# Expert blocks of 256 token slots in place of 128, in a mixture-of-experts stage

## The chip, the cores and the metric

The kernel runs on one core of one Trainium2 chip. The time is device microseconds of that core. Before the change it is 2695.69 us, the median of 3 runs (2694.17 to 2695.85).

## What is computed

The program is a two-layer decoder on an input of 2 x 1024 tokens with 256 features (two Mamba mixers, self-attention, cross-attention, a coupling net). The change is inside one stage, the mixture of experts that ends the self-attention block of layer 0. For its 2048 tokens it computes

```
probs = jax.nn.softmax(xf @ w_gate, axis=-1)
top_w, top_i = jax.lax.top_k(probs, TOP_K)
top_w = top_w / top_w.sum(-1, keepdims=True)
...
for e in range(E):
    gate_e = jnp.sum(jnp.where(top_i == e, top_w, 0.0), axis=-1)
    he = jax.nn.gelu(xf @ w1[e] + b1[e])
    out = out + gate_e[:, None] * (he @ w2[e] + b2[e])
```

with 8 experts (`E`), 2 of them for each token (`TOP_K`), 256 features (`D`) and 1024 hidden units (`F`), all in float32.

## The kernel before, in words

The function `experts` computes each token only for its two experts. There are 2 x 2048 = 4096 pairs of token and expert. They are sorted by expert into blocks of `NSL` = 128 slots. One block belongs to one expert, and an expert whose pairs don't fill its last block leaves slots of it empty. How many pairs each expert gets is only known at run time, so the program is written for the worst case: `NB` = (4096 + 8 x 127) // 128 = 39 blocks, 4992 slots. Every block is computed in full, empty slots too.

Ahead of the blocks stands the routing: gate logits and softmax, the rank of each expert for each token, and a running count that gives each pair its slot. From the counts, VectorE works out the expert of each block (`size_cmp`, `block_cmp`, `owner`). The map from slot to token is turned around by 32 small matmuls (L2221) of two one-hot matrices, `low_hot` and `high_hot`; the second has 3 x `NR` columns, where `NR` is the number of groups of 128 slots (39). Out of it come `token` (which row to fetch) and `target` (where to put the result).

Then the blocks run, each through five steps:

- GpSimd fetches the token rows with an indirect DMA (`gather`, L2465) into one of `XR` = 4 buffers `xs`. It later writes the results with another one (`scatter`, L2472).
- TensorE transposes the rows (`turn`, L2233), and VectorE copies them from PSUM to `xt` (`keep_columns`, L2385).
- TensorE multiplies by `w1` (`first`, L2244): 8 groups of 128 hidden units x 2 halves of the features, so 16 matmuls. The stationary operand is a 128x128 piece of `w1`, and the moving one has as many columns as the block has slots.
- ScalarE applies bias and Gelu to each of the 8 groups (L2452) and writes `hidden`.
- TensorE multiplies by `w2` (`second`, L2258): for each 128 slots 8 matmuls, with a 128x128 piece of `hidden` stationary and 256 columns of `w2` moving. VectorE copies the result to `ys` (`keep_rows`, L2392).

A float32 matmul of the program gives two records in the trace, a transpose gives one. The order on TensorE is fixed by hand: `turn(0)`, `turn(1)`, `first(0)`, and then for each block b `first(b + 1)`, `turn(b + 2)`, `second(b)`. The weights of a block, about 1 MB for each of `w1` (issued by SyncE, L2172) and `w2` (issued by ScalarE, L2427), go into one of `WR` = 3 buffers. The load of `w1` for block b + 3 is issued when the Gelus of block b are done, that of `w2` for block b + 2 when `second(b - 1)` is done. After the last scatter, the results are read back (L2164), weighted and added.

Of the kernel before, what the change touches and what calls it, by code (L numbers as in the profile page):

```python
# [1467 lines left out]
E = 8  # L1468
# [602 lines left out]

NSL = 128
HS = NSL // P
SIZES = T // NSL
WR = 3
NB = (2 * T + E * (NSL - 1)) // NSL
W1ROW = KD * F + FB
W2ROW = FB * D
NR = NB * NSL // P
XR = 4  # L2080


def experts(core, consts, h, res, x, routing, loaded):
# [5 lines left out]
    with core.scope() as s:  # L2089
# [30 lines left out]
        ys = s.sb("ys", [P, 2, HS, D])  # L2120
# [4 lines left out]
        up = banks[:, 0:4, :].rearrange("p b (f t) -> p b f t", f=CH // NSL)[:, :, 0:2, :]  # L2125
        turned = banks[:, 4:6, :].rearrange("p b (f t) -> p (b f) t", f=2)
# [18 lines left out]
        owner_ready, token_ready, target_ready = s.sem("owner_ready"), s.sem("token_ready"), s.sem("target_ready")  # L2145
        w1_loaded = [s.sem(f"w1_loaded{n}") for n in range(WR)]
        w2_loaded = [s.sem(f"w2_loaded{n}") for n in range(WR)]
        xs_loaded = [s.gather_sem(f"xs_loaded{n}") for n in range(XR)]
# [10 lines left out]
        def load_results(engine, n):  # L2159

            for parity in range(2):
                engine.wait_ge(ys_stored[parity], (NB + 1 - parity) // 2 * 16 * HS)
            for c in range(NCH):
                engine.dma_start(rows_in[:, n, 4 * c:4 * c + 4, :],  # L2164
                                 ys_d[n * T + c * CH:n * T + (c + 1) * CH, :].rearrange("(t p) d -> p t d", p=P))\
                      .then_inc(rows_loaded[c], 16)

        @block.sync
        def _(sp):
            def load_first(b):  # L2170
                e = sp.value_load(owner[0:1, b:b + 1], min_val=0, max_val=E - 1)
                sp.dma_start(w1[:, b % WR, :], dram["moe_w1"][bass.ds(e, 1), :, :].rearrange("e p w -> (e p) w"))\  # L2172
                  .then_inc(w1_loaded[b % WR], 16)
# [12 lines left out]

        @block.tensor
        def _(pe):
# [38 lines left out]
            def turn(b):  # L2227
                pe.wait_ge(xs_loaded[b % XR], (b // XR + 1) * 16 * HS)
                if b >= 2:
                    pe.wait_ge(xt_ready, b - 1)  # L2230
                for k in range(KD):
                    for half in range(HS):
                        mm = pe.transpose(xs_t[:, b % 2, k * NSL + half * P:k * NSL + (half + 1) * P],  # L2233
                                          xs[:, b % XR, half, k * P:(k + 1) * P], consts["ident"][:])
                mm.then_inc(xs_turned, 1)

            def first(b):
                pe.wait_ge(xt_ready, b + 1)
                pe.wait_ge(w1_loaded[b % WR], (b // WR + 1) * 16)
                for f in range(FB):  # L2240
                    if b and f % 2 == 0:
                        pe.wait_ge(hidden_ready, (b - 1) * FB + f + 2)
                    for k in range(KD):
                        mm = pe.matmul(up[:, f // 2, f % 2, :], w1[:, b % WR, k * F + f * P:k * F + (f + 1) * P], xt[:, b % 2, k, :],  # L2244
                                       start=(k == 0), stop=(k == KD - 1))
                    if f % 2:
                        mm.then_inc(up_ready, 1)

            def second(b):
                pe.wait_ge(w2_loaded[b % WR], (b // WR + 1) * 16)  # L2250
                pe.wait_ge(hidden_ready, (b + 1) * FB)
                if b >= 2:
                    pe.wait_ge(ys_ready, b - 1)
                elif b:
                    pe.wait_ge(target_ready, 1)
                for half in range(HS):
                    for f in range(FB):
                        mm = pe.matmul(down[:, b % 2, half * D:(half + 1) * D],  # L2258
                                       hidden[:, b % 2, f, half * P:(half + 1) * P],
                                       w2[:, b % WR, f * D:(f + 1) * D],  # L2260
                                       start=(f == 0), stop=(f == FB - 1))
                mm.then_inc(down_ready, 1)
# [33 lines left out]
        def _(dve):  # L2296
# [20 lines left out]
            for i in range(E):  # L2317
# [3 lines left out]
                if i + 1 < E:  # L2321
# [12 lines left out]
            by_tile = running.rearrange("p (e t) -> p e t", e=E)  # L2334
            dve.tensor_tensor(size_cmp[:], by_tile[:, :, NT - 1:NT].to_broadcast([P, E, SIZES]),
                              sizes[:].unsqueeze(1).to_broadcast([P, E, SIZES]), ALU.is_gt)
            flat_slot = slot[:].rearrange("p e t -> p (e t)")
# [43 lines left out]
            def keep_columns(b):  # L2381
                dve.wait_ge(xs_turned, b + 1)
                if b >= 2:
                    dve.wait_ge(up_ready, (b - 1) * (FB // 2))
                dve.tensor_copy(xt[:, b % 2, :, :], xs_t[:, b % 2, 0:KD * NSL].rearrange("p (k t) -> p k t", k=KD))\  # L2385
                   .then_inc(xt_ready, 1)

            def keep_rows(b):
                dve.wait_ge(down_ready, b + 1)
                if b >= 2:  # L2390
                    dve.wait_ge(ys_stored[b % 2], b // 2 * 16 * HS)
                dve.tensor_copy(ys[:, b % 2, :, :], down[:, b % 2, 0:HS * D].rearrange("p (s d) -> p s d", s=HS))\  # L2392
                   .then_inc(ys_ready, 1)
# [30 lines left out]
        def _(act):  # L2424
            def load_second(b):
                e = act.value_load(owner[0:1, b:b + 1], min_val=0, max_val=E - 1)
                act.dma_start(w2[:, b % WR, :], dram["moe_w2"][bass.ds(e, 1), :, :].rearrange("e p w -> (e p) w"))\  # L2427
                  .then_inc(w2_loaded[b % WR], 16)

# [11 lines left out]
            act.wait_ge(owner_ready, 1)  # L2441
            for b in range(WR):
                load_second(b)
            act.wait_ge(high_ready, 1)
            act.activation(high_hot[:, :, 1, :], high_hot[:, :, 0, :], ACT.Copy, scale=part[:, 0:1]).then_inc(high_done, 1)
            for b in range(NB):
                for f in range(FB):
                    if f % 2 == 0:
                        act.wait_ge(up_ready, b * (FB // 2) + f // 2 + 1)
                    if f == 0 and b >= 2:  # L2450
                        act.wait_ge(down_ready, b - 1)
                    act.activation(hidden[:, b % 2, f, :], up[:, f // 2, f % 2, :], ACT.Gelu_apprx_tanh,  # L2452
                                   bias=w1[:, b % WR, KD * F + f:KD * F + f + 1]).then_inc(hidden_ready, 1)
                if 1 <= b < NB + 1 - WR:
                    act.wait_ge(down_ready, b)
                    load_second(b - 1 + WR)
            load_results(act, 1)

        @block.gpsimd
        def _(pool):  # L2460
            def gather(b):
                if b >= XR:
                    pool.wait_ge(xs_turned, b - XR + 1)
                for half in range(HS):
                    pool.indirect_dma_start(out=xs[:, b % XR, half, :], out_offset=None, in_=ht_d,  # L2465
                                            in_offset=bass.IndirectOffsetOnAxis(ap=token[:, HS * b + half:HS * b + half + 1], axis=0))\
                        .then_inc(xs_loaded[b % XR], 16)

            def scatter(b):
                pool.wait_ge(ys_ready, b + 1)  # L2470
                for half in range(HS):
                    pool.indirect_dma_start(out=ys_d,  # L2472
                                            out_offset=bass.IndirectOffsetOnAxis(ap=target[:, HS * b + half:HS * b + half + 1], axis=0),
                                            in_=ys[:, b % 2, half, :], in_offset=None).then_inc(ys_stored[b % 2], 16)
# [255 lines left out]
def layout(i):  # L2730
# [126 lines left out]
```

## Time and profile before

| | |
|---|---|
| median of 3 runs | 2695.69 us |
| the profiled execution | 2695.85 us |
| its span, first to last instruction | 2694.0 us |
| mean granted TensorE clock | 0.957 |
| TensorE matmul busy | 2361.3 us, 88% |
| VectorE busy | 1870.9 us, 69% |
| ScalarE busy | 1339.3 us, 50% |
| GpSimd busy | 1543.2 us, 57% |
| moved by DMA | 239.03 MB, 89 GB/s on average |

The shares are averages over stages with different limits, so they say little about one stage. The blocks run from about 1596 to 1881 us of the span. In the profile's row of 40 slices, each 67 us long, this stretch shows 329, 327 and 329 GB/s of DMA traffic, the highest of the program.

### The profile page before, as it was taken

How to read it: one execution, taken by the hardware profiler on the slowest of the kernel's cores; microseconds unless marked ns; L12 is line 12 of the kernel's file. 1: busy time of each engine (PE TensorE's matmuls, PEld its weight loads, DVE VectorE, ACT ScalarE, POOL GpSimd, SP SyncE). 2: the span in 40 equal slices, each digit the busy share in tenths (PEclk: the TensorE clock that was granted, in tenths of full speed). 3: DMA queues.
4: the chain of work that ended last, by engine and by line, in shares of the span. 5: the costliest groups of instructions: out<-in, count | busy, mean ns of one | idle time of the engine just before them, and what ended most of it. 6: DMA issues, size and time to landing. Idle time of an engine off the chain costs nothing. (4 is left out here: it accounts for less than half of the span.)

```text
span 2694.0 us, 28358 instructions
## 1 busy us (share of the span) xinstructions
PE 2361.3 (88%) x8874; PEld 1077.4 (40%) x8874; DVE 1870.9 (69%) x2587; ACT 1339.3 (50%) x2213; POOL 1543.2 (57%) x1356
## 2 busy tenths in 40 slices
PE   7989899898988778888999769999889989688878
PEld 3323333333333223343433349998433333223322
DVE  2999999999999983347777241111379999994334
ACT  4556565655656443444666423332266556453333
POOL 2999999999999971150000112222179999992010
PEclk9999999999999999999999979999789999999989
DMA  4030412303031100043121059996332130300000
GB/s 179 25 125 1 143 52 84 133 10 125 1 125 52 74 0 24 19 123 63 38 39 25 6 188 329 327 329 233 105 126 79 48 125 1 125 1 22 1 9 32
DMA packets 70204, 239.03 MB, mean 89 GB/s; under 512 B 15819, under 2 KB 35799, under 8 KB 47399
## 3 DMA queue, kind: packets, MB, share of 16 engines
q1 hardware_dynamic: 58292, 183.90, 20.3%
q10 hardware_dynamic: 8018, 43.09, 4.6%
q0 software_dynamic: 3744, 10.23, 1.0%
q8 instruction: 71, 1.16, 0.2%
q14 instruction: 79, 0.64, 0.1%
HBM read 220.60 MB, written 16.38 MB: 88 GB/s over the span
## 5 line engine op out<-in xcount | busy, mean ns | idle before, releaser
L896 POOL TENSOR_TENSOR s_dbu<-s_dx,s_bc 128x512 f32<-128x512 f32 x768 | 968.6, 1290 | 26.4 <-DVE s_psum L564 24.8
L480 PE MATMUL s_psum<-s_hc,ident 128*128 128x512 f32 x1536 | 831.1, 634 | 151.9 <-DVE s_hc L584 131.2
L759 ACT ACTIVATE s_psum<-s_dt,s_a_neg 128x512 f32<-128x512 f32 x768 | 521.7, 688 | 576.9 <-DVE s_hc L584 576.0
L480 PEld LDWEIGHTS s_psum<-s_hc,ident 128*128 128x128 f32 x1536 | 263.8, 193 | 657.7 <-DVE s_hc L584 413.8
L584 DVE TENSOR_TENSOR s_hc<-s_psum,s_bc 128x512 f32<-128x512 f32 x624 | 419.8, 673 | 0.4 <-issue 0.4
L564 DVE TENSOR_TENSOR_SCAN s_psum<-s_psum,s_state,s_dbu 128x512 f32<-128x512 f32 x312 | 394.6, 1277 | 11.4 <-POOL s_dbu L896 6.7
L564 DVE TENSOR_TENSOR_SCAN s_psum<-s_psum,s_dbu 128x512 f32<-128x512 f32 x312 | 381.4, 1223 | 14.9 <-POOL s_dbu L896 12.5
L2015 ACT ACTIVATE s_probs<-s_banks 128x512 f32<-128x512 f32 (+3 forms) x384 | 169.6, 495 | 117.1 <-PE s_banks L1724 85.8
L2452 ACT ACTIVATE s_hidden<-s_banks,s_w 128x128 f32<-128x128 f32 x312 | 97.6, 364 | 194.3 <-PE s_banks L2244 192.5
L163 POOL TENSOR_TENSOR s_pair<-s_res 128x512 f32<-128x512 f32 x4 | 5.1, 1280 | 328.5 <-issue 327.1
L907 POOL TENSOR_TENSOR s_hc<-s_hs,s_bc 128x512 f32<-128x512 f32 x144 | 183.6, 1275 | 14.6 <-DVE s_hs L564 14.6
L432 PE MATMUL s_psum<-s_pad,s_taps 128*128 128x512 f32 x384 | 191.2, 592 | 0.0
L1856 DVE TENSOR_REDUCE s_umax<-s_banks 128x1 f32<-128x512 f32 (+3 forms) x256 | 137.1, 584 | 45.0 <-PE s_banks L1688 24.4
L2472 POOL DMA_INDIRECT moe_out_rows<-s_ys,s_target x39 | 38.6, 989 | 203.1 <-DVE s_ys L2392 203.1
L2244 PEld LDWEIGHTS s_banks<-s_xt,s_w 128*128 128x128 f32 x1248 | 147.4, 194 | 2.5 <-DVE s_xt L2385 0.6
L2244 PE MATMUL s_banks<-s_xt,s_w 128*128 128x128 f32 x1248 | 147.7, 277 | 0.2 <-DVE s_xt L2385 0.2
L1685 PE MATMUL s_banks<-s_stack_k,s_stack_q 96*128 96x512 bf16 (+3 forms) x384 | 127.4, 334 | 20.5 <-DVE s_umax L1856 11.9
L2258 PE MATMUL s_banks<-s_w,s_hidden 128*128 128x256 f32 x624 | 141.0, 379 | 0.0
L1721 PE MATMUL s_banks<-s_stack_q,s_stack_k 99*128 99x512 bf16 (+3 forms) x384 | 124.6, 331 | 4.0 <-ACT s_probs L2015 2.3
L2258 PEld LDWEIGHTS s_banks<-s_w,s_hidden 128*128 128x128 f32 x624 | 115.6, 190 | 14.2
L422 PE MATMUL s_psum<-s_xn,s_w_in 128*128 128x512 f32 x192 | 100.0, 626 | 13.3 <-ACT s_pad L680 10.5
L2385 DVE COPY s_xt<-s_banks 128x256 f32<-128x256 f32 x39 | 16.5, 425 | 135.9 <-PE s_banks L2233 135.9
(325 smaller groups left out, 3272.6 us busy)
## 6 DMA issues: line engine op xcount, KB each, us to landing
s_bc<-fwd_rows SPq DMA_DIRECT2D x64, 1024.0 KB, 4.7
s_w<-in_moe_w SPq DMA_DIRECT2D x39, 1028.0 KB, 5.9
s_w<-in_moe_w ACTq DMA_DIRECT2D x39, 1024.0 KB, 6.8
s_bc<-m_rows SPq DMA_DIRECT2D x32, 1024.0 KB, 4.7
qk_parts<-s_parts SPq DMA_DIRECT2D x48, 128.0 KB, 1.9
s_stack_q<-qk_parts SPq DMA_DIRECT2D x96, 64.0 KB, 2.4
s_stack_k<-qk_parts SPq DMA_DIRECT2D x48, 128.0 KB, 4.4
x<-in_xT SPq DMA_DIRECT2D x4, 512.0 KB, 6.7
```

Source lines behind the costliest of these rows:

```text
L432: mm = pe.matmul(bank(w), taps[:, m * TAPS + j, :], pad[:, m, j:j + CH], start=(j == 0), stop=(j == TAPS - 1))
L480: pe.matmul(psum[:, SCANS + block_no % 2, :], consts["ident"][:], hc[:, unit % PRODUCTS, :], start=(n == 0), stop=(n == NS - 1)).then_inc( ...
L564: dve.tensor_tensor_scan(hs[:] if LENT[i] else h, h, dbu[:, unit % TERMS, :], begin, ALU.mult, ALU.add)\
L584: dve.tensor_tensor(hc[:, unit % PRODUCTS, :], psum[:, unit % SCANS, :], bc[:, 2 * n + 1, :], ALU.mult)\
L759: act.activation(psum[:, unit % SCANS, :], dt[:, g % 2, i // NS, :], ACT.Exp, scale=a_neg[CHUNKS[g][0]][:, i:i + 1]).then_inc(decay_ready, 1)
L896: pool.tensor_tensor(dbu[:, unit % TERMS, :], dx[:, g % 2, i // NS, :], bc[:, 2 * n, :], ALU.mult)\
L907: pool.tensor_tensor(hc[:, unit % PRODUCTS, :], hs[:], bc[:, 2 * (i % NS) + 1, :], ALU.mult)\
L1685: mm = pe.matmul(bank[:, 0:w], stack_q[0:STACK, q % SLOTS, t // 4, j, t % 4 * P:(t % 4 + 1) * P], stack_k[0:STACK, q % SLOTS, j, half * CH ...
L1856: dve.tensor_reduce(to, banks[:, i % 2, 0:w], AX.X, ALU.max).then_inc(max_read, 1)
L2015: act.activation(probs[:, u % 2 * HH + j, 0:w], banks[:, WEIGHT_BANKS[i % len(WEIGHT_BANKS)], 0:w], ACT.Exp)\
L2244: mm = pe.matmul(up[:, f // 2, f % 2, :], w1[:, b % WR, k * F + f * P:k * F + (f + 1) * P], xt[:, b % 2, k, :], start=(k == 0), stop=(k == ...
L2258: mm = pe.matmul(down[:, b % 2, half * D:(half + 1) * D], hidden[:, b % 2, f, half * P:(half + 1) * P], w2[:, b % WR, f * D:(f + 1) * D], ...
```

## The change

The block has 256 slots. The number of blocks falls to (4096 + 8 x 255) // 256 = 23, and the number of slots that are computed rises to 5888. In each block `turn`, `gather` and `scatter` do everything twice, once for each half of 128 slots. `first` keeps its 16 matmuls with 256 moving columns each, a Gelu has 256 columns, and `second` has 16 matmuls. `w1` and `w2` have two buffers in place of three, and `xs` has three in place of four (each twice as large). `NR` becomes 46. The core of the diff:

```
-NSL = 128
-HS = NSL // P
-SIZES = T // NSL
-WR = 3
+NSL = 256
 NB = (2 * T + E * (NSL - 1)) // NSL
 NR = NB * NSL // P
-XR = 4
+XR = 3
...
-        w1 = s.sb("w1", [P, WR, W1ROW])
-        w2 = s.sb("w2", [P, WR, W2ROW])
+        w1 = s.sb("w1", [P, 2, W1ROW])
+        w2 = s.sb("w2", [P, 2, W2ROW])
-        size_cmp = s.sb("size_cmp", [P, E, SIZES])
+        size_cmp = s.sb("size_cmp", [P, E, E])
-        xs = s.sb("xs", [P, XR, HS, D])
+        xs = s.sb("xs", [P, XR, 2, D])
...
             sp.wait_ge(owner_ready, 1)
-            for b in range(WR):
+            for b in range(2):
                 load_first(b)
-            for b in range(NB - WR):
+            for b in range(NB - 2):
                 sp.wait_ge(hidden_ready, (b + 1) * FB)
-                load_first(b + WR)
+                load_first(b + 2)
...
                 for k in range(KD):
-                    for half in range(HS):
+                    for half in range(2):
                         mm = pe.transpose(...)
...
-                        mm = pe.matmul(up[:, f // 2, f % 2, :], w1[:, b % WR, ...], xt[:, b % 2, k, :],
+                        mm = pe.matmul(up[:, f, :], w1[:, b % 2, ...], xt[:, b % 2, k, :],
                                        start=(k == 0), stop=(k == KD - 1))
...
-                for half in range(HS):
+                for half in range(2):
                     for f in range(FB):
                         mm = pe.matmul(down[:, b % 2, half * D:(half + 1) * D], ...)
...
-                if 1 <= b < NB + 1 - WR:
+                if 1 <= b < NB - 1:
                     act.wait_ge(down_ready, b)
-                    load_second(b - 1 + WR)
+                    load_second(b + 1)
```

TensorE's instructions from the end of the routing on, before. `s_high_hot` is the one-hot matrix, `s_xs` the fetched rows, `s_xt` the transposed ones, and `s_w` stands for `w1` and `w2`:

```order
L2221 MATMUL s_banks<-s_high_hot,s_low_hot 128x117 x32
L2233 MATMUL s_banks<-ident,s_xs 128x128 x4
L2244 MATMUL s_banks<-s_xt,s_w 128x128 x32
L2233 MATMUL s_banks<-ident,s_xs 128x128 x2
L2258 MATMUL s_banks<-s_w,s_hidden 128x256 x8
L2244 MATMUL s_banks<-s_xt,s_w 128x128 x16
L2233 MATMUL s_banks<-ident,s_xs 128x128 x2
L2258 MATMUL s_banks<-s_w,s_hidden 128x256 x8
```

The same place after (line numbers fall by 3):

```order
L2218 MATMUL s_banks<-s_high_hot,s_low_hot 128x138 x32
L2230 MATMUL s_banks<-ident,s_xs 128x128 x8
L2241 MATMUL s_banks<-s_xt,s_w 128x256 x32
L2230 MATMUL s_banks<-ident,s_xs 128x128 x4
L2255 MATMUL s_banks<-s_w,s_hidden 128x256 x16
L2241 MATMUL s_banks<-s_xt,s_w 128x256 x16
L2230 MATMUL s_banks<-ident,s_xs 128x128 x4
L2255 MATMUL s_banks<-s_w,s_hidden 128x256 x16
```

The sequence is the same. A block has twice the transposes, twice the matmuls of `second`, and the same number in `first` with twice the columns.

GpSimd at the start of the blocks, before; `moe_in_rows` is the DRAM tensor of the token rows, `moe_out_rows` that of the results:

```order
L2477 TENSOR_TENSOR s_high_hot<-s_high_hot,s_iota 128x32x39
L2465 DMA s_xs<-moe_in_rows,s_token 128x256 x5
L2472 DMA moe_out_rows<-s_ys,s_target 9088x256
L2465 DMA s_xs<-moe_in_rows,s_token 128x256
L2472 DMA moe_out_rows<-s_ys,s_target 9088x256
```

And after:

```order
L2474 TENSOR_TENSOR s_high_hot<-s_high_hot,s_iota 128x32x46
L2462 DMA s_xs<-moe_in_rows,s_token 128x256 x8
L2469 DMA moe_out_rows<-s_ys,s_target 9984x256 x2
L2462 DMA s_xs<-moe_in_rows,s_token 128x256 x2
L2469 DMA moe_out_rows<-s_ys,s_target 9984x256 x2
```

Each fetch and each write of a block is now two DMAs, one behind the other on GpSimd, and the one-hot product ahead of them is wider (32 x 46 elements in place of 32 x 39).

## Rows read from the trace of the kernel before

**Rows 1.** Busy time by stretch of the blocks, all instructions; the first row names the columns.

```profile
core 0: us, PE busy (x) PEld busy (x) DVE busy (x) ACT busy (x) POOL busy (x), PEclk, DMA share, GB/s
1650.00:1700.00 50.00, 50.00 (x348) 47.19 (x347) 5.52 (x13) 16.92 (x55) 13.73 (x14) 1.00 0.93 328
```

**Rows 2.** Waits, 1595 to 1885 us: who for whom, us in total, times, longest.

```profile
ACT s_hidden L2452 <- PE s_banks L2244: 192.5, 118, 15.7
PE s_banks L2233 <- DMA s_xs<-moe_in_rows,s_token: 7.4, 1, 7.4
```

**Rows 3.** Timeline, PE, one block: start us, us, engine, line, xcount, [idle before].

```profile
1707.04 0.38 PE L2233 MATMUL s_banks<-ident,s_xs 128*128 128x128 f32 x2
1707.26 3.62 PE L2258 MATMUL s_banks<-s_w,s_hidden 128*128 128x256 f32 x16
1710.71 3.73 PE L2244 MATMUL s_banks<-s_xt,s_w 128*128 128x128 f32 x32
1714.28 0.27 PE L2233 MATMUL s_banks<-ident,s_xs 128*128 128x128 f32 x1
```

**Rows 4.** Single lines, whole trace: xcount, ns min/median/max, first and last start.

```profile
L2244 PE MATMUL s_banks<-s_xt,s_w x1248: 272/275/582, 1596.3 to 1873.6; 128*128 128x128 f32 x179
L2258 PE MATMUL s_banks<-s_w,s_hidden x624: 379/379/382, 1605.8 to 1880.4; 128*128 128x256 f32 x156
L2233 PE MATMUL s_banks<-ident,s_xs x78: 272/273/448, 1595.0 to 1866.5; 128*128 128x128 f32 x78
```

**Rows 5.** Groups by form, 1610 to 1867 us: xcount | busy us, mean ns | idle before.

```profile
L2244 PEld LDWEIGHTS s_banks<-s_xt,s_w 128*128 128x128 f32 x1146 | 133.6, 192 | 1.8
L2452 ACT ACTIVATE s_hidden<-s_banks,s_w 128x128 f32<-128x128 f32 x288 | 90.0, 364 | 170.8 <-PE s_banks L2244 169.1
L2472 POOL DMA_INDIRECT moe_out_rows<-s_ys,s_target x36 | 35.6, 990 | 188.3 <-DVE s_ys L2392 188.3
L2385 DVE COPY s_xt<-s_banks 128x256 f32<-128x256 f32 x36 | 15.3, 425 | 121.1 <-PE s_banks L2233 121.1
```

**Rows 6.** The page's groups, ScalarE, 512 columns.

```profile
L759 ACT ACTIVATE s_psum<-s_dt,s_a_neg 128x512 f32<-128x512 f32 x768 | 521.7, 688 | 576.9 <-DVE s_hc L584 576.0
```

**Rows 7.** Line L2172, the loads of w1, whole trace.

```profile
DMA to landing us min/median/max: 4.6/5.9/15.6
```

**Rows 8.** Timeline of the start: one-hot products, gathers, first transposes and matmuls.

```profile
1578.51 1.46 DVE L2359 TENSOR_TENSOR s_high_hot<-s_iota,s_high 128x1248 bf16<-128x1248 f32 x1
1580.05 3.20 POOL L2477 TENSOR_TENSOR s_high_hot<-s_high_hot,s_iota 128x1248 bf16<-128x1248 bf16 x1 [35.27 <-DVE s_high_hot L2359]
1589.65 1.18 POOL L2465 DMA_INDIRECT s_xs<-moe_in_rows,s_token  x1 [6.40 <-DVE s_token L2370]
...
1593.64 0.95 POOL L2465 DMA_INDIRECT s_xs<-moe_in_rows,s_token  x1 [0.30 <-issue]
...
1595.00 1.09 PE L2233 MATMUL s_banks<-ident,s_xs 128*128 128x128 f32 x4 [7.38 <-DMA s_xs<-moe_in_rows,s_token]
1596.25 9.52 PE L2244 MATMUL s_banks<-s_xt,s_w 128*128 128x128 f32 x64 [0.16 <-DVE s_xt L2385]
```

**Rows 9.** Line L2465, the first five gathers, 1585 to 1598 us.

```profile
DMA to landing us min/median/max: 2.7/3.1/5.2
```

**Rows 10.** Busy time by stretch at the start; columns as in rows 1.

```profile
1592.00:1594.00 2.00, 0.00 (x0) 0.00 (x0) 0.00 (x0) 0.00 (x0) 1.39 (x3) 0.50 0.98 398
1598.00:1600.00 2.00, 2.00 (x11) 2.00 (x11) 0.00 (x0) 0.63 (x2) 0.00 (x0) 0.50 0.24 66
1602.00:1604.00 2.00, 2.00 (x20) 2.00 (x20) 0.00 (x0) 1.25 (x4) 0.00 (x0) 1.00 0.00 0
```

**Rows 11.** Timeline of the end: last copy, last scatter, the loads of the results.

```profile
1880.78 0.42 DVE L2392 COPY s_ys<-s_banks 128x256 f32<-128x256 f32 x1 [3.03 <-PE s_banks L2258]
...
1881.48 0.97 POOL L2472 DMA_INDIRECT moe_out_rows<-s_ys,s_target  x1 [2.48 <-DVE s_ys L2392]
...
1883.94 2.56 SPq L2164 DMA_DIRECT2D s_rows_in<-moe_out_rows  x4
```

More of the change, by code:

```diff
@@ L2124, in experts @@
         banks = s.psum("banks", [P, 8, CH])
-        up = banks[:, 0:4, :].rearrange("p b (f t) -> p b f t", f=CH // NSL)[:, :, 0:2, :]
+        up = banks[:, 0:4, :].rearrange("p b (f t) -> p (b f) t", f=2)
         turned = banks[:, 4:6, :].rearrange("p b (f t) -> p (b f) t", f=2)
@@ L2145, in experts @@
         owner_ready, token_ready, target_ready = s.sem("owner_ready"), s.sem("token_ready"), s.sem("target_ready")
-        w1_loaded = [s.sem(f"w1_loaded{n}") for n in range(WR)]
-        w2_loaded = [s.sem(f"w2_loaded{n}") for n in range(WR)]
+        w1_loaded = [s.sem("w1_loaded0"), s.sem("w1_loaded1")]
+        w2_loaded = [s.sem("w2_loaded0"), s.sem("w2_loaded1")]
         xs_loaded = [s.gather_sem(f"xs_loaded{n}") for n in range(XR)]
@@ L2161, in load_results @@
             for parity in range(2):
-                engine.wait_ge(ys_stored[parity], (NB + 1 - parity) // 2 * 16 * HS)
+                engine.wait_ge(ys_stored[parity], (NB + 1 - parity) // 2 * 32)
             for c in range(NCH):
@@ L2171, in load_first @@
                 e = sp.value_load(owner[0:1, b:b + 1], min_val=0, max_val=E - 1)
-                sp.dma_start(w1[:, b % WR, :], dram["moe_w1"][bass.ds(e, 1), :, :].rearrange("e p w -> (e p) w"))\
-                  .then_inc(w1_loaded[b % WR], 16)
+                sp.dma_start(w1[:, b % 2, :], dram["moe_w1"][bass.ds(e, 1), :, :].rearrange("e p w -> (e p) w"))\
+                  .then_inc(w1_loaded[b % 2], 16)
             for c in range(NCH):
@@ L2227, in turn @@
             def turn(b):
-                pe.wait_ge(xs_loaded[b % XR], (b // XR + 1) * 16 * HS)
+                pe.wait_ge(xs_loaded[b % XR], (b // XR + 1) * 32)
                 if b >= 2:
@@ L2238, in first @@
                 pe.wait_ge(xt_ready, b + 1)
-                pe.wait_ge(w1_loaded[b % WR], (b // WR + 1) * 16)
+                pe.wait_ge(w1_loaded[b % 2], (b // 2 + 1) * 16)
                 for f in range(FB):
@@ L2243, in first @@
                     for k in range(KD):
-                        mm = pe.matmul(up[:, f // 2, f % 2, :], w1[:, b % WR, k * F + f * P:k * F + (f + 1) * P], xt[:, b % 2, k, :],
+                        mm = pe.matmul(up[:, f, :], w1[:, b % 2, k * F + f * P:k * F + (f + 1) * P], xt[:, b % 2, k, :],
                                        start=(k == 0), stop=(k == KD - 1))
@@ L2249, in second @@
             def second(b):
-                pe.wait_ge(w2_loaded[b % WR], (b // WR + 1) * 16)
+                pe.wait_ge(w2_loaded[b % 2], (b // 2 + 1) * 16)
                 pe.wait_ge(hidden_ready, (b + 1) * FB)
@@ L2259, in second @@
                                        hidden[:, b % 2, f, half * P:(half + 1) * P],
-                                       w2[:, b % WR, f * D:(f + 1) * D],
+                                       w2[:, b % 2, f * D:(f + 1) * D],
                                        start=(f == 0), stop=(f == FB - 1))
@@ L2334, in _ @@
             by_tile = running.rearrange("p (e t) -> p e t", e=E)
-            dve.tensor_tensor(size_cmp[:], by_tile[:, :, NT - 1:NT].to_broadcast([P, E, SIZES]),
-                              sizes[:].unsqueeze(1).to_broadcast([P, E, SIZES]), ALU.is_gt)
+            dve.tensor_tensor(size_cmp[:], by_tile[:, :, NT - 1:NT].to_broadcast([P, E, E]),
+                              sizes[:].unsqueeze(1).to_broadcast([P, E, E]), ALU.is_gt)
             flat_slot = slot[:].rearrange("p e t -> p (e t)")
@@ L2384, in keep_columns @@
                     dve.wait_ge(up_ready, (b - 1) * (FB // 2))
-                dve.tensor_copy(xt[:, b % 2, :, :], xs_t[:, b % 2, 0:KD * NSL].rearrange("p (k t) -> p k t", k=KD))\
+                dve.tensor_copy(xt[:, b % 2, :, :], xs_t[:, b % 2, :].rearrange("p (k t) -> p k t", k=KD))\
                    .then_inc(xt_ready, 1)
@@ L2390, in keep_rows @@
                 if b >= 2:
-                    dve.wait_ge(ys_stored[b % 2], b // 2 * 16 * HS)
-                dve.tensor_copy(ys[:, b % 2, :, :], down[:, b % 2, 0:HS * D].rearrange("p (s d) -> p s d", s=HS))\
+                    dve.wait_ge(ys_stored[b % 2], b // 2 * 32)
+                dve.tensor_copy(ys[:, b % 2, :, :], down[:, b % 2, :].rearrange("p (s d) -> p s d", s=2))\
                    .then_inc(ys_ready, 1)
@@ L2426, in load_second @@
                 e = act.value_load(owner[0:1, b:b + 1], min_val=0, max_val=E - 1)
-                act.dma_start(w2[:, b % WR, :], dram["moe_w2"][bass.ds(e, 1), :, :].rearrange("e p w -> (e p) w"))\
-                  .then_inc(w2_loaded[b % WR], 16)
+                act.dma_start(w2[:, b % 2, :], dram["moe_w2"][bass.ds(e, 1), :, :].rearrange("e p w -> (e p) w"))\
+                  .then_inc(w2_loaded[b % 2], 16)
             for c in range(NCH):
@@ L2441, in _ @@
             act.wait_ge(owner_ready, 1)
-            for b in range(WR):
+            for b in range(2):
                 load_second(b)
@@ L2451, in _ @@
                         act.wait_ge(down_ready, b - 1)
-                    act.activation(hidden[:, b % 2, f, :], up[:, f // 2, f % 2, :], ACT.Gelu_apprx_tanh,
-                                   bias=w1[:, b % WR, KD * F + f:KD * F + f + 1]).then_inc(hidden_ready, 1)
-                if 1 <= b < NB + 1 - WR:
+                    act.activation(hidden[:, b % 2, f, :], up[:, f, :], ACT.Gelu_apprx_tanh,
+                                   bias=w1[:, b % 2, KD * F + f:KD * F + f + 1]).then_inc(hidden_ready, 1)
+                if 1 <= b < NB - 1:
                     act.wait_ge(down_ready, b)
-                    load_second(b - 1 + WR)
+                    load_second(b + 1)
             load_results(act, 1)
@@ L2463, in gather @@
                     pool.wait_ge(xs_turned, b - XR + 1)
-                for half in range(HS):
+                for half in range(2):
                     pool.indirect_dma_start(out=xs[:, b % XR, half, :], out_offset=None, in_=ht_d,
-                                            in_offset=bass.IndirectOffsetOnAxis(ap=token[:, HS * b + half:HS * b + half + 1], axis=0))\
+                                            in_offset=bass.IndirectOffsetOnAxis(ap=token[:, 2 * b + half:2 * b + half + 1], axis=0))\
                         .then_inc(xs_loaded[b % XR], 16)
@@ L2470, in scatter @@
                 pool.wait_ge(ys_ready, b + 1)
-                for half in range(HS):
+                for half in range(2):
                     pool.indirect_dma_start(out=ys_d,
-                                            out_offset=bass.IndirectOffsetOnAxis(ap=target[:, HS * b + half:HS * b + half + 1], axis=0),
+                                            out_offset=bass.IndirectOffsetOnAxis(ap=target[:, 2 * b + half:2 * b + half + 1], axis=0),
                                             in_=ys[:, b % 2, half, :], in_offset=None).then_inc(ys_stored[b % 2], 16)
@@ L2760, in layout @@
     a["moe_again"] = np.broadcast_to(np.where(first, np.float32(0), np.float32(1)), (P, E * B * QT))
-    a["moe_sizes"] = np.broadcast_to(np.arange(SIZES, dtype=np.float32) * NSL, (P, SIZES))
+    a["moe_sizes"] = np.broadcast_to(np.arange(E, dtype=np.float32) * NSL, (P, E))
     a["moe_order"] = np.broadcast_to(np.arange(NB, dtype=np.float32), (P, NB))
```

2 lines of the change are left out of this document (1 added, 1 removed).

## The prediction

> **What bounds the kernel now.** The page's averages don't decide this, so I first looked at the stretch of the blocks alone. Its busy times show TensorE busy for 50.00 of 50.00 us at the full clock (granted 1.00, the 2.4 GHz level), while the DMA engines are at 0.93 of their share and 328 GB/s; VectorE, ScalarE and GpSimd are below 17 us each [rows 1]. So two resources are candidates, and the next view is who waits for whom. Over all 39 blocks TensorE waits for a DMA once, 7.4 us before its first transpose, and never for a weight load; ScalarE waits 192.5 us for TensorE [rows 2]. A stream bound by DMA would show TensorE idle ahead of `first` or `second`. The bound is TensorE, and what it does per block sets the stage.
>
> The timeline of one block gives the price of each step as the distance between starts (a group's own length has the tail of its last matmul in it) [rows 3]. The 2 transposes take 1707.26 - 1707.04 = 0.22 us, `second` 1710.71 - 1707.26 = 3.45 us, `first` 1714.28 - 1710.71 = 3.57 us. A block takes 7.24 us. Per record this is 3.57 / 32 = 111.6 ns with 128 moving columns and 3.45 / 16 = 215.6 ns with 256. The counts of records in the whole trace, 1248, 624 and 78, are 39 times 32, 16 and 2 [rows 4]. Check: 39 x 7.24 = 282.4 us, less 0.4 for the two transposes ahead of `first(0)`, is 282.0; the trace has 1880.78 - 1596.25 = 284.5 from the first matmul of `first(0)` to the copy behind the last `second` [rows 8, 11]. The 2.5 us between them are the start at half clock: the granted clock is 0.50 until about 1600 us and 1.00 at 1602 [rows 10].
>
> **The blocks after the change.** `first` has 32 records of 256 columns with a 128x128 float32 piece stationary. That is the very form that `second` runs now, 215.6 ns each: 32 x 0.2156 = 6.90 us. `second` has 32 records in place of 16: 6.90 us. There are 4 transposes: 0.44 us. Together 14.24 us for 256 slots, against 2 x 7.24 = 14.48 for the same slots before. So per slot nearly nothing is won (0.24 us in 14.48, the small fixed part of the 128-column records), but there are more slots: 23 x 14.24 = 327.5 us against 282.4. That is +45.1 us. The two transposes ahead of the loop are counted twice as long and belong to the start: -0.4. Term of the blocks: **+44.7 us**. Its cause is padding. Every block is computed in full, and the worst case grows from 4992 to 5888 slots, by 18%.
>
> The fewer weight loads (23 in place of 39 pairs, 32 MB less) are hidden now and stay hidden. I count them as 0.
>
> **What must stay hidden.** ScalarE: a Gelu of 128 columns takes 364 ns, an activation of 512 columns 688 ns [rows 5, 6]; 8 of 256 columns are between 2.9 and 5.5 us of 14.24. VectorE: two copies of 512 columns, each at most twice 425 ns. GpSimd: four indirect DMAs of about 1.3 us from start to start, 5.3 us [rows 5, 8]. Each of them has less load per microsecond than before or about the same.
>
> The third weight buffer goes. The load of `w1` for block b + 2 is issued when the Gelus of block b end, about 1 us into what follows `first(b)`. Before `first(b + 2)` TensorE still has `turn`, `second`, `first`, `turn` and `second`: 3 x 6.90 + 0.88 = 21.6 us, so 20 us are left. At the very start this is `first(1)`, `turn` and `second(0)`, 14.2 us, so 13 us. A load lands after 5.9 us in the median; the 15.6 us of the slowest belong to the start, where six loads share the queues [rows 7]. `w2` has about the same 21 us. Two buffers are enough: 0, and a few us for one late load in the start as upper end.
>
> **The start.** The one-hot products widen from 1248 to 1472 elements: 224 x 1.46 / 1248 = +0.26 us on VectorE and 224 x 3.20 / 1248 = +0.57 us on GpSimd [rows 8], one after the other, and both before the matmuls of L2221. The comparisons for owner and size get 2 x 64 + 2 x 128 = 384 elements narrower, -0.45 at VectorE's rate of 1.17 ns per element. The 32 matmuls with 138 in place of 117 columns add 0.1. Sum +0.5, between 0 and 0.8.
>
> Then the gathers. TensorE needs `turn(0)` and `turn(1)` before `first(0)`. Now these are the first two gathers, and after the change the first four. The fourth is issued 1593.64 - 1589.65 = 3.99 us behind the first [rows 8]. The DMA engines are at 0.98 with the six weight loads there [rows 10], and the first gather needs 5.2 us to land; the least loaded one takes 2.7, the median of five is 3.1 [rows 9]. With four weight loads in place of six, 4.2 MB and not 6.3 at about 400 GB/s, the queues are empty some 5 us earlier, at the first gather. So I take 2.9 us for the fourth. Then four transposes of `turn(1)` at half clock, 0.9 us. `first(0)` starts at 1589.65 + 0.5 + 3.99 + 2.9 + 0.9 = 1597.9, against 1596.25 [rows 8]: **+1.7 us**, between +0.8 and +4.3 (a landing of 5.2 us and wide products of +0.8). The time at half clock I leave at 2.5 us; TensorE now has a gap between the two `turn`s, and that may move it by 1 us either way.
>
> **The end.** The last copy is twice as wide (0.42 us for 256 columns, so 0.27 to 0.42 more), and the last scatter is two DMAs in a row, 1.27 us more. Results are read 2.46 us after the scatter's issue, at 1883.94 [rows 11], and then all goes on as before: **+1.5 us**, between 1.2 and 3.
>
> **The sum**: 44.7 + 1.7 + 1.5 = 47.9 us, on the profiled execution's own 2695.85 us (span 2694.0 and 1.85 around it): 2743.8 us. The median of the runs is 0.16 below that execution, which doesn't matter here.
>
> A rule to weigh against it: the trace has a record with twice the columns at 1.93 times the price [rows 3]. The Trainium skill, page "TensorE: Matmul & The Clock Gate", section "Back-to-back issue gap", says of pairs of weight load and matmul that 128 columns sustain about 81 ns each and 512 only about 131. By that, 256 columns would be at some 98 ns, 1.2 times the price of 128, and wider blocks would be a gain. In this kernel's float32 stream the trace disagrees: 215.6 against 111.6 ns.
>
> **Rivals.**
>
> - **The weight load sets the pace of `first`**, and the columns are free. For it: the load engine is busy 133.6 us of 257 for these records alone, that is 1146 loads at 117 ns, hardly above the matmuls' 111.6 [rows 5]. Then `first` stays at 3.57 us for 256 columns, a block takes 10.91, the stage 23 x 10.91 = 250.9, and with start and end the change is -28.7: 2667 us. It decides in favour of the change from a `first` of 4.8 us, or 150 ns a record. Against it: `second` loads pieces of the same shape and type, with 256 columns moving, and pays 215.6 ns. Chance 2%.
> - **Twice the columns cost only 1.2 times the price in `first` alone**: `first` 4.3 us, a block 11.65, the stage 268, in all -12: 2684 us. This is what the skill's rule gives for these records. The same row speaks against it. Chance 1%.
> - **DMA sets the pace.** A block moves 328 GB/s x 7.24 us = 2.4 MB now. After, it would be two weight loads and twice the rows, 2.6 MB, 8.0 us, and the stage 184 us: about 2600 us. For it: 0.93 of the DMA share. Against it: TensorE has no idle time in the blocks. Chance 1%.
> - **Two weight buffers are too few**, each load late by 1 us: +23, 2767 us. It needs a landing of over 20 us, and none takes that. Chance 1%. That one of the first loads or gathers is late is a milder case, +3 to +6, 2747 to 2750 us. Chance 7%.
>
> **How the numbers follow.** The forecast has 88%, by its own range from 2740 to 2748. The case of a late start takes the range up to 2750. The block term rests on a row of exactly the form that comes, so 0.5% on it is +-1.6 us. I give 2738 to 2750. A measurement of this kernel can tell 0.2%, about 5.4 us, from no change. The three cases that make the kernel faster hold 4%, a result within 0.2% would need several terms to miss at once, 1% out of the forecast's share, and slower has 95%.
>
> **What would show it.** In the profile after: 736 records each of `first` and `second`, both with 256 columns and about 379 ns long, the steps 6.90, 6.90 and 0.44 us apart; TensorE still without idle time in the blocks, DMA at some 180 GB/s (2.6 MB in 14.24 us); `first(0)` some 1.7 us later; and the last copy about 330 us behind it. The prediction is wrong if the records of `first` are closer than 215 ns, if TensorE waits for `w1` or `w2`, or if the granted clock falls below 1.00 in the blocks.

## The result and the profile after

The changed kernel takes 2743.43 us, the median of 4 runs (2740.24 to 2744.16), against 2695.12 us beside it (2694.17 to 2695.85): a ratio of 1.0171 with a 95% interval of 1.0155 to 1.0186. It is 48.3 us slower. The forecast was 2743.8.

The profiled execution took 2750.91 us (span 2748.8), 7 us above the median; where these 7 us lie comes below. TensorE, one block in the timeline (start us, us, engine, line, form, xcount), answering to [rows 3]:

```profile
1703.20 0.60 PE L2230 MATMUL s_banks<-ident,s_xs 128*128 128x128 f32 x4
1703.64 7.07 PE L2255 MATMUL s_banks<-s_w,s_hidden 128*128 128x256 f32 x32
1710.55 7.07 PE L2241 MATMUL s_banks<-s_xt,s_w 128*128 128x256 f32 x32
1717.45 0.60 PE L2230 MATMUL s_banks<-ident,s_xs 128*128 128x128 f32 x4
```

The distances between starts are 0.44, 6.91 and 6.90 us, in all 14.25 us a block. The number of records of the two lines, the first and the last start:

```profile
L2241 PE MATMUL s_banks<-s_xt,s_w x736: 378/379/635, 1602.7 to 1916.8; 128*128 128x256 f32 x184
L2255 PE MATMUL s_banks<-s_w,s_hidden x736: 379/379/383, 1618.1 to 1930.6; 128*128 128x256 f32 x184
```

736 is 23 x 32. Busy times of a stretch of the blocks, with the columns of [rows 1]:

```profile
1650.00:1700.00 50.00, 50.00 (x240) 44.04 (x239) 4.84 (x7) 10.95 (x27) 13.55 (x14) 1.00 0.55 186
```

TensorE is busy without a gap, as before. The DMA traffic is down from 328 to 186 GB/s, and nobody gains from it. The other engines have less to do than TensorE by a wide margin. The waits between 1590 and 1935 us show the same picture: TensorE waits for the gathers of the start alone, now twice, and never for weights.

```profile
ACT s_hidden L2449 <- PE s_banks L2241: 253.9, 92, 18.8
PE s_banks L2230 <- DMA s_xs<-moe_in_rows,s_token: 8.7, 2, 6.4
```

The start of the blocks, answering to [rows 8]:

```profile
1582.49 1.69 DVE L2356 TENSOR_TENSOR s_high_hot<-s_iota,s_high 128x1472 bf16<-128x1472 f32 x1
1592.96 0.19 DVE L2367 CAST s_token<-s_shift 128x46 int32<-128x46 f32 x1
1598.03 0.94 POOL L2462 DMA_INDIRECT s_xs<-moe_in_rows,s_token  x1 [0.30 <-issue]
1598.41 1.09 PE L2230 MATMUL s_banks<-ident,s_xs 128*128 128x128 f32 x4 [6.43 <-DMA s_xs<-moe_in_rows,s_token]
1601.77 1.12 PE L2230 MATMUL s_banks<-ident,s_xs 128*128 128x128 f32 x4 [2.27 <-DMA s_xs<-moe_in_rows,s_token]
1602.67 15.17 PE L2241 MATMUL s_banks<-s_xt,s_w 128*128 128x256 f32 x64
```

`turn(0)` and `turn(1)` were one row of four matmuls. Now they are two rows, with a gap of 2.27 us for the gathers of block 1 between them. And the end, answering to [rows 11]:

```profile
1931.00 0.69 DVE L2389 COPY s_ys<-s_banks 128x512 f32<-128x512 f32 x1 [6.21 <-PE s_banks L2255]
1931.97 0.97 POOL L2469 DMA_INDIRECT moe_out_rows<-s_ys,s_target  x1 [4.23 <-DVE s_ys L2389]
1933.24 0.97 POOL L2469 DMA_INDIRECT moe_out_rows<-s_ys,s_target  x1 [0.30 <-issue]
1935.67 2.62 SPq L2161 DMA_DIRECT2D s_rows_in<-moe_out_rows  x4
```

Four points cut the stage into pieces. The first is the start of the stage's first matmul (gate logits); in the kernel before it is this row, and the token cast is the second one:

```profile
1556.11 8.81 PE L2192 MATMUL s_banks<-s_h,s_gate 128*8 128x512 f32 x16 [10.15 <-PEq L56]
1588.58 0.18 DVE L2370 CAST s_token<-s_shift 128x39 int32<-128x39 f32 x1
```

and after it is

```profile
1560.48 8.82 PE L2189 MATMUL s_banks<-s_h,s_gate 128*8 128x512 f32 x16 [10.15 <-PEq L56]
```

| piece | before | after | difference | forecast |
|---|---|---|---|---|
| ahead of the stage | 1556.11 | 1560.48 | +4.4 | 0 |
| stage start to token cast | 32.47 | 32.48 | 0.0 | +0.5 |
| token cast to `first(0)` | 7.67 | 9.71 | +2.0 | +1.2 |
| `first(0)` to the last copy | 284.53 | 328.33 | +43.8 | +44.7 |
| last copy to the load of results | 3.16 | 4.67 | +1.5 | +1.5 |
| from there to the end of the span | 810.06 | 813.13 | +3.1 | 0 |

Within the stage these are +47.4 us, and the medians differ by 48.3. The 4.4 and 3.1 us outside it belong to this one execution, as the first experiment shows.

### The profile page after: what moved, and what is told of

The parts are those of the page before. It is cut to its first block and busy times, and to the rows that moved or that the text cites. A ratio compares the mean times of both kernels' runs of the same rounds, so it can differ in the third digit from the quotient of the medians.

```text
span 2748.8 us, 27150 instructions
## 1 busy us (share of the span) xinstructions
PE 2400.8 (87%) x8488; PEld 1097.0 (40%) x8488; DVE 1871.0 (68%) x2555; ACT 1318.9 (48%) x2085; POOL 1555.8 (57%) x1370
## 5 line engine op out<-in xcount | busy, mean ns | idle before, releaser
L480 PE MATMUL s_psum<-s_hc,ident 128*128 128x512 f32 x1536 | 821.1, 626 | 162.4 <-DVE s_hc L584 143.1
L2449 ACT ACTIVATE s_hidden<-s_banks,s_w 128x256 f32<-128x256 f32 x184 | 77.1, 470 | 253.9 <-PE s_banks L2241 253.9
L2469 POOL DMA_INDIRECT moe_out_rows<-s_ys,s_target x46 | 45.5, 989 | 236.1 <-DVE s_ys L2389 229.1
L2241 PE MATMUL s_banks<-s_xt,s_w 128*128 128x256 f32 x736 | 163.6, 381 | 0.0
L2255 PE MATMUL s_banks<-s_w,s_hidden 128*128 128x256 f32 x736 | 162.5, 379 | 0.0
L2241 PEld LDWEIGHTS s_banks<-s_xt,s_w 128*128 128x128 f32 x736 | 140.8, 191 | 19.2
L2255 PEld LDWEIGHTS s_banks<-s_w,s_hidden 128*128 128x128 f32 x736 | 138.3, 190 | 17.9
L2382 DVE COPY s_xt<-s_banks 128x512 f32<-128x512 f32 x23 | 15.9, 692 | 155.1 <-PE s_banks L2230 155.1
```

The source lines that it names most:

```text
L480: pe.matmul(psum[:, SCANS + block_no % 2, :], consts["ident"][:], hc[:, unit % PRODUCTS, :], start=(n == 0), stop=(n == NS - 1)).then_inc( ...
L2241: mm = pe.matmul(up[:, f, :], w1[:, b % 2, k * F + f * P:k * F + (f + 1) * P], xt[:, b % 2, k, :], start=(k == 0), stop=(k == KD - 1))
L2255: mm = pe.matmul(down[:, b % 2, half * D:(half + 1) * D], hidden[:, b % 2, f, half * P:(half + 1) * P], w2[:, b % 2, f * D:(f + 1) * D], s ...
```

## Experiments

My theory: TensorE computes every block in full, so the time follows the number of slots. 23 blocks of 256 are 5888 slots, 18% more than 4992, at nearly the same price per slot; some 3 us are start and end. Rivals: a slot has become dearer (two weight buffers, double indirect DMAs), DMA traffic sets or slows the pace, or the load of the weights does, so that wider blocks should have helped.

Each kernel's profile was cut at the same points. "Cast to copy" is the time from the token cast to the last copy: 292.2 us before, 338.0 after. The kernel before ran beside the others: with 2695.46 us (25 runs, 2688.31 to 2700.78) beside 20 blocks, 40 blocks, two weight buffers and no reloads, and with 2696.41 (15 runs, 2690.22 to 2702.00) beside the other four.

### The changed kernel once more

No edit.

> The changed kernel as it is, once more beside the others. It tells how much of the profile's differences outside the blocks (4 us ahead of the stage, 3 behind it) is the spread of single executions: the stage of the blocks should again be 328.3 us long within 1, and what lies ahead of the stage may come out anywhere within some 6 us. Rival (the stages around it have become slower by the change): they are again 4 and 3 us longer than before.

Measured: 2744.01 us (5 runs, 2743.07 to 2744.46), ratio 1.0173 with an interval of 1.0159 to 1.0187. The span of its profiled execution is 2740.9 us, 7.9 less than that of the other one. These rows are the stage's first matmul, `first(0)`, the last copy and the load of the results; the token cast is at 1586.99:

```profile
1553.12 9.85 PE L2189 MATMUL s_banks<-s_h,s_gate 128*8 128x512 f32 x16 [10.15 <-PEq L56]
1597.00 15.36 PE L2241 MATMUL s_banks<-s_xt,s_w 128*128 128x256 f32 x64
1925.51 0.69 DVE L2389 COPY s_ys<-s_banks 128x512 f32<-128x512 f32 x1 [6.21 <-PE s_banks L2255]
1930.18 2.50 SPq L2161 DMA_DIRECT2D s_rows_in<-moe_out_rows  x4
```

The blocks take 328.51 us, against 328.33. The stage starts at 1553.12, 7.4 us earlier than in the other execution of the same code and 3.0 earlier than before the change. So what lies ahead of the stage differs from execution to execution: in all ten profiles here the stage starts between 1550.0 and 1560.5 us. Behind the stage it is 2740.9 - 1930.18 = 810.7 us, against 810.1 before and 813.1 in the other execution. So neither part was slowed by the change. The stage itself, from its first matmul to the load of the results, takes 377.1 us here, 375.2 in the other execution and 327.8 before: a cost of 47.4 to 49.2 us.

### 20 blocks of 256 slots

```
-NB = (2 * T + E * (NSL - 1)) // NSL
+NB = 20
```

> The changed kernel with 20 blocks of 256 slots in place of 23 (5120 slots, with no guarantee for every routing). Theory (the change costs what its additional padded slots cost on TensorE, 14.24 us per block of 256): 3 blocks less give -42.7 us, narrower one-hot products -0.5, so about 2700 us, within 3 us of the kernel of 128-slot blocks with 40 blocks (also 5120 slots), which runs beside it. Rival (a slot has become dearer by the two buffers, by the double indirect DMAs or by the start and end): at equal slots this kernel stays 20 us or more above the other one.

Measured: 2702.05 us (10 runs), ratio 1.0025 with an interval of 1.0015 to 1.0035. Against the 2743.4 us of 23 blocks it is 41.4 us less, where 43.2 was expected. `first(0)` and the last copy:

```profile
1592.93 15.83 PE L2241 MATMUL s_banks<-s_xt,s_w 128*128 128x256 f32 x64
1879.15 0.69 DVE L2389 COPY s_ys<-s_banks 128x512 f32<-128x512 f32 x1 [6.21 <-PE s_banks L2255]
```

The blocks take 286.22 us, 42.1 less than with 23, or 14.04 for each block left out. The 0.6 us that are missing to 3 x 14.25 lie in the time at half clock: `first(0)` and `first(1)` take 1608.60 - 1592.93 = 15.67 us here and 15.01 in the changed kernel. Taking away three blocks takes away nearly the whole loss.

### 40 blocks of 128 slots

```
-NB = (2 * T + E * (NSL - 1)) // NSL
+NB = 40
```

(in the kernel before)

> The kernel before with 40 blocks of 128 slots in place of 39 (5120 slots). Theory: one more block of 7.24 us on TensorE, nothing else, +7.3 us: 2702.4 us. Rival (blocks are hidden beside other work or paced by DMA): another step than 7.24 us, 0 or 8.

Measured: 2705.72 us (4 runs), ratio 1.0046 with an interval of 1.0028 to 1.0064; 3.3 us more than expected. The blocks take 1892.21 - 1600.31 = 291.90 us, 7.4 more than with 39, as the theory has it. In the profiled execution the rest lies outside the stage, which starts at 1560.41 us, 4.3 later than before; whether that is chance, these 4 runs don't show.

Cast to copy is 299.2 us here and 296.0 with 20 blocks of 256. Both kernels compute 5120 slots. From the cast to the load of the results, so with the longer end of the wide blocks, it is 302.4 us here and 300.7 there. At equal slots the wide blocks are not dearer but 2 us cheaper in the profiles, and 3.7 in the medians, of which 3 may be what is open above. That rules out the rival of the dearer slot, which asked for 20 us more.

### Two weight buffers with 128 slots

```
-WR = 3
+WR = 2
...
-XR = 4
+XR = 3
```

(in the kernel before)

> The kernel before, 128 slots, 39 blocks, with two weight buffers in place of three and three buffers xs in place of four. Theory: a load of w1 has 3.45 + 3.57 + 3.45 + 0.44 us less about 1.4, some 9.5 us, and lands in 5.9; so nothing in the blocks, and in the start the first gather lands behind four weight loads in place of six, up to -2.4 us: 2693 us, between 2692 and 2696. Rival (two buffers are too few): TensorE idles before first or second in many blocks, 1 us each, +39 us.

Measured: 2694.94 us (10 runs), ratio 1.0000 with an interval of 0.9990 to 1.0010. From 1600 us to the end of the blocks TensorE waits for nobody. The start is shorter, as expected: from the cast at 1587.12 to `first(0)` at 1592.92 it is 5.80 us in place of 7.67. The first row below is `turn(0)`, ahead of which TensorE waits 5.11 us and not 7.38 as in [rows 8]:

```profile
1591.28 0.66 PE L2233 MATMUL s_banks<-ident,s_xs 128*128 128x128 f32 x2 [5.11 <-DMA s_xs<-moe_in_rows,s_token]
1592.44 0.69 PE L2233 MATMUL s_banks<-ident,s_xs 128*128 128x128 f32 x2 [0.50 <-DMA s_xs<-moe_in_rows,s_token]
1592.92 8.92 PE L2244 MATMUL s_banks<-s_xt,s_w 128*128 128x128 f32 x64
```

Fewer weight loads stand ahead of the first gather: between 1588 and 1590 us, where it is issued, the DMA share is 0.00 here, and before the change it is still 0.98 behind the first gather [rows 10]. The third buffer did nothing for the blocks, even with the short ones, where the slack is the smallest.

### No reloads of weights

```
             for b in range(WR):
                 load_first(b)
-            for b in range(NB - WR):
-                sp.wait_ge(hidden_ready, (b + 1) * FB)
-                load_first(b + WR)
...
-                if 1 <= b < NB + 1 - WR:
-                    act.wait_ge(down_ready, b)
-                    load_second(b - 1 + WR)
```

(in the kernel before, with TensorE's waits for the loads held at the first of each buffer)

> The kernel before without the weight loads behind the first three blocks: every block uses the weights that lie in its buffer, which leaves out 36 of 39 pairs of loads, 74 MB (the result of the experts is another one). Theory (TensorE sets the pace, DMA traffic is hidden and doesn't slow it): 7.24 us per block as before, 2695 us within 2. Rival (DMA sets the pace, or slows TensorE's reads): a block becomes shorter, by 0.2 to 2 us, 8 to 80 us in all.

Measured: 2697.57 us (10 runs), ratio 1.0009 with an interval of 0.9999 to 1.0019. A stretch of its blocks:

```profile
1650.00:1700.00 50.00, 50.00 (x346) 47.11 (x345) 5.74 (x14) 17.45 (x56) 13.47 (x14) 1.00 0.12 38
```

The DMA share falls from 0.93 to 0.12 and the traffic from 328 to 38 GB/s, and TensorE runs 346 records in 50 us, as it ran 348 before [rows 1]. Its blocks take 1884.13 - 1599.46 = 284.67 us, against 284.53. The median is 2.1 us above that of the kernel before. The 76 MB of loads left out (163 MB moved in all, 239 before) were free. So the 16 pairs of loads that the change saves could bring nothing.

### `first` in matmuls of 64 columns

```
-                    for k in range(KD):
-                        mm = pe.matmul(up[:, f // 2, f % 2, :], w1[...], xt[:, b % 2, k, :],
+                    for part_c in range(2):
+                        cols = slice(part_c * 64, (part_c + 1) * 64)
+                        for k in range(KD):
+                            mm = pe.matmul(up[:, f // 2, f % 2, cols], w1[...], xt[:, b % 2, k, cols],
```

(in the kernel before)

> The kernel before, blocks of 128 slots, with first() in matmuls of 64 moving columns, twice as many of them (64 records a block), each with its own weight load. Theory 1 (columns set the pace down to 64): a record costs 111.6 - 104.0 / 2 = 59.6 ns, first 3.81 in place of 3.57 us, +9.5 us in all: about 2705 us. Theory 2 (the load of 128x128 float32 weights, at about 107 to 117 ns each, is right below the matmuls of 128 columns and sets the pace under them): 64 records of 107 to 117 ns, first 6.9 to 7.5 us, +130 to +153 us: about 2825 to 2850 us. I expect the second.

Measured: 2843.92 us (4 runs), ratio 1.0550 with an interval of 1.0532 to 1.0568, +147.5 us. One block in the timeline:

```profile
1701.95 7.25 PE L2246 MATMUL s_banks<-s_xt,s_w 128*128 128x64 f32 x64
1709.04 0.39 PE L2233 MATMUL s_banks<-ident,s_xs 128*128 128x128 f32 x2
1709.26 3.62 PE L2260 MATMUL s_banks<-s_w,s_hidden 128*128 128x256 f32 x16
```

64 records take 7.09 us, 110.8 ns each. With 128 columns it was 111.6, and with 256 it is 215.6. From 128 to 64 columns the price doesn't fall any more: there is a floor, and the block of 128 slots sits at it.

That the floor is the weight load isn't shown by the price alone, since any fixed price of a record would look the same. The load records of the kernel before speak for it. Their length grows with the columns of the weights: 192 ns for 128x128 float32 [rows 5], 134 for 64 columns (L2568) and 110 for 32:

```profile
L1194 PEld LDWEIGHTS s_banks<-s_probs,s_ones_pair 128*32 128x32 f32 x32 | 1.1, 110 | 2.3 <-issue 2.3
```

From 32 to 128 columns this is (192 - 110) / 96 = 0.85 ns for each. An estimate from it is 109 ns for 128 columns, close to the 110.8. Nor does every float32 record cost that much: the 16 transposes of L2197, with 8 moving columns and load records of 136 ns, take (1565.94 - 1564.86) / 16 = 68 ns each at the full clock.

```profile
1564.86 1.16 PE L2197 MATMUL s_banks<-ident,s_gate_t 8*128 8x8 f32 x16
1565.94 1.09 PE L2203 MATMUL s_banks<-ident,s_h 128*128 128x128 f32 x8
```

The Trainium skill, page "TensorE: Matmul & The Clock Gate", section "LDWEIGHTS (loading the stationary operand)", gives the time of a weight load as the number of its columns divided by 1.2 GHz, an estimate of 107 ns for 128; by that rule the trace agrees, with 110.8. The transposes of L2197 lie below it: they load 128 columns too, and stand 68 ns apart.

39 blocks at 7.09 - 3.57 = 3.52 us more are 137 us. The blocks took 2028.55 - 1594.37 = 434.2 us, 149.7 more than before. The other 12 us are at the start, and I had not expected them; they are the subject of the last section.

### `first(0)` ahead of `turn(1)`

```
             turn(0)
-            turn(1)
             first(0)
+            turn(1)
```

(in the changed kernel)

> The changed kernel with first(0) ahead of turn(1) on TensorE. Theory (two of the 48 us are the wait for the gathers of block 1, which first(0) doesn't need): first(0) starts 2.3 us earlier and turn(1) costs 0.4 to 0.9 us behind it, -1.4 to -2 us, about 2741.7 us, hardly to be measured in the total but to be seen in the profile as the distance from the token cast to first(0), 7.5 in place of 9.7 us. Rival (the start isn't what the two extra us are): the distance stays.

Measured: 2743.88 us (5 runs, 2743.40 to 2754.07), ratio 1.0183 with an interval of 1.0166 to 1.0201. The same time as the changed kernel. From its cast at 1587.73 `first(0)` is 7.41 us away and not 9.7, as expected, but cast to copy is 338.8 us, against 338.0 and 338.5. The gain is given back in the next rows:

```profile
1595.14 9.80 PE L2241 MATMUL s_banks<-s_xt,s_w 128*128 128x256 f32 x32 [0.85 <-DVE s_xt L2382]
1604.78 0.60 PE L2230 MATMUL s_banks<-ident,s_xs 128*128 128x128 f32 x4
1606.17 7.17 PE L2241 MATMUL s_banks<-s_xt,s_w 128*128 128x256 f32 x32 [0.78 <-DVE s_xt L2382]
```

`first(0)` takes 9.64 us. At the full clock it would be 6.90, and in the changed kernel it was 1617.68 - 1602.67 - 6.90 = 8.1 (`first(0)` and `first(1)` together, less one at full clock). More of it runs at half clock here: the granted clock is 0.50 up to 1600 us in this profile, 4.9 us behind the start of `first(0)`. In the changed kernel `first(0)` started at 1602.67, and the clock rose within the stretch from 1604 to 1606, about 2.4 us later. The row of this kernel (PEclk is the third number from the end):

```profile
1598.00:1600.00 2.00, 2.00 (x7) 1.55 (x6) 0.00 (x0) 0.84 (x2) 0.74 (x1) 0.50 0.43 131
```

and that of the changed one:

```profile
1604.00:1606.00 2.00, 2.00 (x8) 1.72 (x7) 0.00 (x0) 0.20 (x1) 0.00 (x0) 0.73 0.24 70
```

`turn(1)` now stands between the two, and behind it `first(1)` has a new wait of 0.78 us for VectorE's copy of block 1: together 1606.17 - 1604.78 = 1.39 us. The 2.3 us won are less than these 1.39 and the 1.5 of `first(0)`.

### A leaner start with 128 slots

The kernel before with `WR = 2` and with `first(0)` ahead of `turn(1)`, as above.

> The kernel before (128 slots, 39 blocks) with two weight buffers and with first(0) ahead of turn(1), a candidate for faster than both. Theory: the start is shorter by 1.9 us through four weight loads in place of six ahead of the first gather, and by 0.5 to 1 through the order, the blocks are the same: -2.5 us, 2692.8 us, within what can be told from no change. Rival: the two buffers cost something in the blocks that one profile didn't show: 2696 us or more.

Measured: 2694.40 us (11 runs), ratio 0.9992 with an interval of 0.9983 to 1.0001. The start is 5.35 us from cast to `first(0)`, but cast to copy is 290.8 us, 1.4 less than before and 1.0 more than with the two buffers alone. It can't be told from the kernel before. No version here is measurably faster than that one.

## Why the prediction was right, and where its terms were off

- **TensorE bounds the stage**: shown. It has no gap in the blocks before or after, and taking away 76 MB of loads left the blocks at 284.7 us, against 284.5.
- **The price of a block, 14.24 us**: 14.25 measured. The records of `first` took the price of the form that `second` had already, 6.90 us for 32.
- **The blocks, +44.7**: +43.8. The 0.9 us lie in the term for the half clock, which I held at 2.5 us on both sides. 23 blocks at 14.24, less 0.9 for the `turn`s ahead, are 326.6 us, and 328.3 were measured, so 1.7 remain. The rows behind `first(1)`, before and after, give the size of the term itself:

```profile
1605.61 0.38 PE L2233 MATMUL s_banks<-ident,s_xs 128*128 128x128 f32 x2
1617.68 0.60 PE L2230 MATMUL s_banks<-ident,s_xs 128*128 128x128 f32 x4
```

Before, `first(0)` and `first(1)` took 1605.61 - 1596.25 = 9.36 us in place of 7.14, so the half clock cost 2.2 us and not 2.5. After, they took 1617.68 - 1602.67 = 15.01 in place of 13.80, so it cost 1.2. The few tenths left over on either side lie in the last step to the copy and in the rounding of the block. `first(0)` started 2.4 us ahead of the rise of the clock after the change, and 3.8 to 5.8 us ahead of it before [rows 8, 10]: part of the slow time now lies in the `turn`s and the gap between them.
- **Weight buffers, 0**: shown by the two-buffer kernel, which ran with the smaller slack, and by the changed kernel, where TensorE never waits for a weight load.
- **The start, +1.7**: +2.1, from two misses of opposite sign, so that it came this close is in part luck. The wide products and narrower comparisons came out at 0.0 and not +0.5. From the product at [rows 8] to the cast it is 10.47 us in place of 10.07, so the products cost +0.4; the comparisons give 0.4 back. In the other execution of the same code the first of these is 10.83 us, and the two come to +0.4, near the forecast; so the 0.0 holds for one execution only. The fourth gather wasn't seen by TensorE after 2.9 us but after 1601.77 - 1598.03 = 3.7. The queues were as empty as I had reckoned (DMA share 0.16 between 1592 and 1594 us, against 0.98 at the start before [rows 10]), so the weight loads are not the reason. Nor is it that others are issued close ahead of it. These are the landings of the first six gathers after the change:

```profile
DMA to landing us min/median/max: 2.7/2.8/3.7
```

The 3.7 is the fourth alone. The fifth to the eighth, with more of them ahead at the same distance, land in 2.7 to 2.8 us, and with 128 slots and the leaner start the fourth, with three ahead, lands in 2.8. In all four profiles with 256 slots the fourth takes longest, 3.7 to 4.0 us, where the others need 2.6 to 3.1; so it is hardly chance. What delays it stays open.

- **The end, +1.5**: +1.5.
- **The spread**: that I gave the forecast a range from 2740 to 2748 was tight. Single executions of the same kernel differ by more than I took from three runs: the changed one has 2735 to 2751 us over all executions of its first measurement, and the one before 2688 to 2702 in the runs beside the experiments. The median is inside, and the profiled execution with 2750.91 is not, nor is it inside the 2738 to 2750 that I gave in the end.

The rival of the weight load was half right. Its premise holds as far as it goes: there is a floor of 110.8 ns, and the records with 128 columns are at it, as the experiment with 64 shows. Its conclusion does not. With 256 columns the columns set the pace, and what is gained is the difference between 111.6 and 215.6 / 2 = 107.8 ns, 3%. I had called it "the small fixed part" of the 128-column records. It is more likely the floor, but at 128 columns floor and columns are so close that these runs can't tell the two apart.

The rival of DMA had a price that could not have come about: 8.0 us a block, where TensorE needs at least 3.57 + 6.90 + 0.44 = 10.91 even if `first` costs what it did before.

## What to carry to other kernels

When work is padded to blocks of a fixed size and the program must hold the worst case, count the padded slots first: here 18% more slots at 3% less per slot in one of two matmuls. A larger block pays only as long as the moving columns of a matmul take less time than the floor of a record. With 128x128 float32 weights here, that floor was 110.8 ns, and the columns reach it at about 130 (an estimate from 215.6 ns for 256): halving the 128 columns saved nothing per record, and doubling them saved 3% per column. The DMA engines at a share of 0.93 did not bound this stage, whose TensorE had no gap: look at who waits, not at the GB/s.

## What I had not expected of the hardware

TensorE can be busy without a gap and still not be granted the full clock. In the kernel with matmuls of 64 columns, the two `first` at the start ran 27.4 us at half clock, and the clock rose only behind the first matmuls of `second` with 256 columns. The rows are the timeline and then the stretches (columns as in [rows 1]):

```profile
1594.37 27.57 PE L2246 MATMUL s_banks<-s_xt,s_w 128*128 128x64 f32 x128 [0.16 <-DVE s_xt L2387]
1622.16 4.56 PE L2260 MATMUL s_banks<-s_w,s_hidden 128*128 128x256 f32 x16
...
1600.00:1606.00 6.00, 6.00 (x30) 6.00 (x29) 0.00 (x0) 1.25 (x4) 0.00 (x0) 0.50 0.00 0
1622.00:1624.00 2.00, 2.00 (x7) 1.64 (x6) 0.42 (x1) 0.60 (x2) 0.00 (x0) 0.50 0.00 0
1624.00:1626.00 2.00, 2.00 (x11) 1.77 (x10) 0.00 (x0) 0.00 (x0) 0.00 (x0) 0.98 0.84 234
```

The same place with 128 columns had the full clock by 1602 us, some 6 us behind `first(0)` [rows 10]. It cost 13 us, where the kernel before loses 2.2: 128 records in 27.4 us, 214 ns each, in place of 110.8 ns (14.2 us). Once up, the clock stayed at 1.00 through the later stretches of 64-column matmuls, which stand between wider ones (1.00 from 1650 to 1850 us). Why it stayed down at the start was not tried further.
